# Mean and root of x made beside each stage's measuring; first context group loaded a stage earlier

## The edit

`moments_of` does the VectorE part of the header for any slice of tiles, and `root_of` takes the root with a power of -0.5 on GpSimd. Tiles 0 to 7 get theirs inside the memory stage, tiles 8 to 63 inside the l0 ffn's first pair, between GpSimd's `hid` and `mid` low parts; from then on each pair's new moments are made one pair later in the same place, and the last eight tiles in the l1 xattn. The load of `lw` moves into the buffer of h1, behind its last reader. The first context group is loaded in the l0 ffn, ScalarE normalises before it copies K, and in the l1 ffn ScalarE normalises the first chunk while GpSimd's low part of the weights waits for the maximum.

```diff
@@ -143,6 +143,26 @@
         act.activation(delta, spread, ACT.Sqrt).then_inc(rooted, 1)
 
     return moments, root, normalized
+
+
+def moments_of(dve, m, tiles, sem, count):
+
+    s6, mean, delta, spread = m.S6[:, tiles], m.mean[:, tiles], m.delta[:, tiles], m.spread[:, tiles]
+    mean_e, m2_e, mean_o, m2_o = (s6[:, :, k] for k in (1, 2, 4, 5))
+    dve.tensor_tensor(mean, mean_e, mean_o, ALU.add)
+    dve.tensor_tensor(delta, mean_e, mean_o, ALU.subtract)
+    dve.tensor_tensor(spread, m2_e, m2_o, ALU.add).then_inc(sem, 1)
+    dve.wait_ge(sem, count + 1)
+    dve.tensor_scalar(mean, mean, 0.5, None, ALU.mult)
+    dve.scalar_tensor_tensor(delta, delta, 0.25, delta, ALU.mult, ALU.mult)
+    dve.tensor_scalar(spread, spread, 1.0 / P, 1e-5, ALU.mult, ALU.add).then_inc(sem, 1)
+    dve.wait_ge(sem, count + 2)
+    dve.tensor_tensor(spread, spread, delta, ALU.add).then_inc(sem, 1)
+
+
+def root_of(pool, m, tiles):
+
+    return pool.tensor_tensor(m.rstd[:, tiles], m.spread[:, tiles], m.minus_half[:, 0:tiles.stop - tiles.start], ALU.pow)
 
 
 def normed(dve, m, dst, t, src=None):
@@ -489,6 +509,7 @@
         FOUR, AFTER = 4, 12
         groups = [(n, n + 8) for n in range(0, NT - 8, 8)] + [(NT - 8, NT - 4), (NT - 4, NT)]
         head2, halved = st.sb("head2", [P, 2]), st.sem("halved")
+        first_tiles, half_set, first_moments, first_root = slice(0, 8), st.sem("half_set"), st.sem("first_moments"), st.sem("first_root")
         cover, eye_bf = st.sb("cover", [P, P], BF16), st.sb("eye_bf", [P, S], BF16)
         qx, ctxT = [st.sb(f"qx{j}", [P, 2, 2, S]) for j in range(3)], st.two("ctxT", [P, FOUR, P])
         spread_q = [[st.sb(f"spread_q{j}_{part}", [P, H, S], F32R) for part in ("hi", "lo")] for j in range(2)]
@@ -504,6 +525,7 @@
              "ready", "spread", "lined", "z_made", "scored", "exped", "weighed", "mixed", "kept", "reduced", "floored",
              "powered", "var_made", "capped", "logged", "rooted", "squared", "erred", "refined", "scaled", "weighted",
              "added"))
+        measured = st.sem("measured")
         z = [m.B[0][:, j * CH:j * CH + CH] for j in range(2)]
         s_banks = m.A_all[:].rearrange("p (n c) -> p n c", n=4)
         out_bank = [m.B[1][:, j * CH:j * CH + CH] for j in range(2)]
@@ -568,6 +590,7 @@
                         .then_inc(weighted, 1)
 
                 line(0)
+                pool.memset(m.minus_half[:], -0.5).then_inc(half_set, 1)
                 pool.wait_ge(halved, 1)
 
                 def step(u):
@@ -576,6 +599,10 @@
                         when((u + 7) // FOUR, line, NT // FOUR)
                     quad_at(u, 6, scale)
                     quad_at(u, 7, weight)
+                    if u == 24:
+                        pool.wait_ge(first_moments, 3)
+                        pool.wait_ge(half_set, 1)
+                        root_of(pool, m, first_tiles).then_inc(first_root, 1)
 
                 each_step(step)
 
@@ -627,7 +654,8 @@
                 def measure(g, n, k):
                     dve.wait_ge(added, g + 1)
                     for t in range(g * FOUR, g * FOUR + FOUR):
-                        dve.bn_stats(m.S6[:, t, :], m.X[:, t, :])
+                        last = dve.bn_stats(m.S6[:, t, :], m.X[:, t, :])
+                    last.then_inc(measured, 1)
 
                 dve.tensor_tensor(head2[:], m.head4[:, 0:2], m.head4[:, 2:4], ALU.add).then_inc(halved, 1)
                 dve.memset(cover[:], 0.0).then_inc(ready, 1)
@@ -646,6 +674,9 @@
                     group_at(u, 5, refine)
                     quad_at(u, 8, add)
                     quad_at(u, 9, measure)
+                    if u == 22:
+                        dve.wait_ge(measured, 2)
+                        moments_of(dve, m, first_tiles, first_moments, 0)
 
                 each_step(step)
 
@@ -766,6 +797,7 @@
         self.wq, self.wk, self.wv, self.wo = (sb(f"x{n}", [P, P]) for n in ("wq", "wk", "wv", "wo"))
         self.bq, self.bk, self.bv = (sb(f"x{n}", [P, 1]) for n in ("bq", "bk", "bv"))
         self.bo, self.rows = sb("xbo", [1, P]), sb("xrows", [P, NB], I32)
+        self.ctxT = sb("xctxT", [P, 4, P])
         self.l0f_in = [nc.alloc_semaphore(f"early_l0f{n}") for n in range(2)]
         self.l1x_in = nc.alloc_semaphore("early_l1x")
 
@@ -787,6 +819,7 @@
         sp.dma_start(self.bv[:], d["l1x_bv"][0:1, :].rearrange("o c -> c o")).then_inc(self.l1x_in, 16)
         for b in range(2):
             sp.dma_start(self.rows[b * S:b * S + S], d["l1x_mask"]).then_inc(self.l1x_in, 16)
+        sp.dma_start(self.ctxT[:], d["ctxT"][:, 0:4]).then_inc(self.l1x_in, 16)
 
 
 def l0_ffn(nc, m, d, own):
@@ -797,7 +830,8 @@
     e = m.early
     w1, w2, h1, h2, w3, s, s3 = e.w1, e.w2, e.h1, e.h2, e.w3, e.s, e.s3
     BLOCK, NBL = 32, 9 * P // 32
-    lw, big, inv = sb("lw", [P, 9 * P]), sb("big", [P, NBL]), sb("inv", [P, NBL])
+    lw = h1.rearrange("p n k -> p (n k)")[:, 0:9 * P]
+    big, inv = sb("big", [P, NBL]), sb("inv", [P, NBL])
     lq = lw
     blocks = lambda x: x[:].rearrange("p (n k) -> p n k", k=BLOCK)
     CHUNK_PAIRS = NCH // 2
@@ -805,7 +839,10 @@
     PRODUCTS = ((HI, HI), (HI, LO), (LO, HI))
     plain = lambda x: x.bitcast(F32)
     with Stage(nc, "l0f") as st:
-        norm_moments, norm_root, normalized = norm_header(m, st, NT)
+        rest = slice(8, NT)
+        pair = lambda it: slice(it * 8, it * 8 + 8)
+        rest_moments, rest_root, pair_measured, pair_moments = (
+            st.sem(n) for n in ("rest_moments", "rest_root", "pair_measured", "pair_moments"))
         both = lambda name, shape: [st.sb(f"{name}_{part}", shape, F32R) for part in ("hi", "lo")]
         w1s, w2s = both("w1", [P, F * P]), both("w2", [P, F * P])
         h1s, h2s = both("h1", [P, F, F * P]), both("h2", [P, F, F * P])
@@ -828,8 +865,9 @@
         with nc.Block() as block:
             @block.sync
             def _(sp):
-                sp.dma_start(lw[:], d["l1f_w"]).then_inc(loaded, 16)
                 e.load_l1x(sp, d)
+                sp.wait_ge(h_lo, 1)
+                sp.dma_start(lw, d["l1f_w"]).then_inc(loaded, 16)
 
             @block.gpsimd
             def _(pool):
@@ -854,6 +892,13 @@
                     for j in range(2):
                         for o in range(F):
                             hid_low(it, j, o)
+                    if it == 0:
+                        pool.wait_ge(rest_moments, 3)
+                        for first in range(8, NT, 8):
+                            root_of(pool, m, slice(first, first + 8)).then_inc(rest_root, 1)
+                    else:
+                        pool.wait_ge(pair_moments, 3 * it)
+                        root_of(pool, m, pair(it - 1))
                     for j in range(2):
                         for o in range(F):
                             mid_low(it, j, o)
@@ -942,7 +987,6 @@
 
             @block.scalar
             def _(act):
-                norm_root(act)
                 def copy_x(it, j):
                     act.wait_ge(turned[j], past(it + 1))
                     act.copy(xs[j][HI][:], banks[j][1]).then_inc(x_hi[j], 1)
@@ -994,7 +1038,6 @@
 
             @block.vector
             def _(dve):
-                norm_moments(dve)
                 def x_low(it, j):
                     dve.wait_ge(x_hi[j], past(it + 1))
                     dve.tensor_tensor(xs[j][LO][:], banks[j][1], plain(xs[j][HI][:]), ALU.subtract).then_inc(x_lo[j], 1)
@@ -1012,9 +1055,12 @@
 
                 def update(it, j):
                     dve.wait_ge(scaled_y[j], past(it + 1))
-                    add_tiles(dve, m, added[j], it + 1, it, it * 8 + 4 * j, y[j][:].rearrange("p (t w) -> p t w", t=TPC))
+                    return add_tiles(dve, m, added[j], it + 1, it, it * 8 + 4 * j,
+                                     y[j][:].rearrange("p (t w) -> p t w", t=TPC))
 
                 def norm_x(it, j):
+                    if it:
+                        dve.wait_ge(rest_root, 7)
                     dve.wait_ge(turned[j], past(it))
                     normed_chunk(dve, m, xn[j], it * 8 + 4 * j).then_inc(normed_x[j], 1)
 
@@ -1035,9 +1081,14 @@
                     for j in range(2):
                         for o in range(F):
                             hide(it, j, o)
+                    if it == 0:
+                        moments_of(dve, m, rest, rest_moments, 0)
                     if it > 0:
                         for j in range(2):
-                            update(it - 1, j)
+                            last = update(it - 1, j)
+                        last.then_inc(pair_measured, 1)
+                        dve.wait_ge(pair_measured, it)
+                        moments_of(dve, m, pair(it - 1), pair_moments, 3 * (it - 1))
                     if it + 1 < CHUNK_PAIRS:
                         for j in range(2):
                             norm_x(it + 1, j)
@@ -1274,7 +1325,7 @@
         if projected:
             e = m.early
```

(54 more changed lines are left out.)

## The computation

```python
def _layernorm(x, axis=-1, eps=1e-05):
    m = jnp.mean(x, axis=axis, keepdims=True)
    v = jnp.var(x, axis=axis, keepdims=True)
    return (x - m) / jnp.sqrt(v + eps)
# l0 xattn (gated memory), l0 ffn (gated: silu(x w1) * (x w2), then h1, h2, w3 with gelu), l1 xattn (16 heads),
# l1 ffn (quantised; its scales come from the maximum of |norm(x)|), then l2 and l3 in the same manner
```

## Where the time went without the edit

| | before |
|---|---|
| time, median of 3 (lowest to highest) | 1658.38 us (1651.38 to 1669.7) |
| profiled execution: time | 1669.85 us |
| profiled execution: span, slowest of 8 cores | 1668.1 us (cores 1639.7 to 1668.1) |
| granted TensorE clock, mean, of 8 cores | 0.903 to 0.931 |
| busy: PE, DVE, ACT, POOL | 85%, 55%, 52%, 36% |
| first instruction of l0 ffn, l1 xattn, l1 ffn | 266.2, 781.2, 1077.3 us |

### Profiler output for the unedited kernel

The page is one execution under the profiler, slowest core; times in us unless marked ns, Lnnn a source line. Parts: engine busy times, 40 slices in busy tenths (PEclk is TensorE's granted clock), DMA queues, the critical chain, the costliest instruction groups (busy, mean ns, idle before and its releaser), DMA issues. The chain is left out here.

```text
span 1668.1 us, 34095 instructions; the slowest of 8 cores (1639.7 to 1668.1 us)
## 1 busy us (share of the span) xinstructions
PE 1412.0 (85%) x13783; PEld 1061.1 (64%) x13783; DVE 916.1 (55%) x1773; ACT 860.1 (52%) x1499; POOL 594.1 (36%) x632
## 2 busy tenths in 40 slices
PE   5789995999999999998899999699970778497686
PEld 4456664888888888886676666477750555255363
DVE  6535566132132132132688888779798666474473
ACT  6634445354354354352887777432986432263361
POOL 5046656245252252250332333273000400182471
PEclk9768887999999999998999999989995789598798
DMA  6111120000000000000000000000202420000000
GB/s 181 48 27 31 31 79 23 1 1 0 1 1 0 1 1 1 1 1 13 21 16 20 15 21 10 2 1 1 114 19 94 124 79 1 13 2 14 13 9 19
DMA packets 33415, 43.75 MB, mean 26 GB/s; under 512 B 15422, under 2 KB 22380, under 8 KB 32492
## 3 DMA queue, kind: packets, MB, share of 16 engines
q1 hardware_dynamic: 32108, 41.47, 8.4%
q10 hardware_dynamic: 1152, 0.11, 0.1%
HBM read 34.25 MB, written 5.24 MB: 24 GB/s over the span
## 5 line engine op out<-in xcount | busy, mean ns | idle before, releaser
L1011 DVE TENSOR_TENSOR early_w<-A,early_s 128x512 f32<-128x512 f32 x16 | 11.1, 692 | 327.6 <-PE A L917 327.6
L841 POOL TENSOR_TENSOR l0f_hid_lo<-l0f_value,l0f_hid_hi 128x512 fp32r<-128x512 f32 x64 | 85.6, 1345 | 208.6 <-ACT l0f_hid_hi L958 206.1
L1703 POOL TENSOR_TENSOR l1x_kx<-l1x_kT,l1x_head_of 128x512 f32<-128x512 f32 x64 | 66.6, 1040 | 186.6 <-PE A L1873 147.2
L846 POOL TENSOR_TENSOR l0f_mid_lo<-l0f_value,l0f_mid_hi 128x512 fp32r<-128x512 f32 x64 | 82.5, 1290 | 78.2 <-ACT l0f_mid_hi L965 78.2
L1734 DVE TENSOR_REDUCE l1x_top<-A 128x16 f32<-128x1024 f32 x64 | 78.2, 1222 | 33.7 <-PE A L1873 33.7
L589 DVE TENSOR_TENSOR memory_cT<-A,memory_decay 128x512 f32<-128x512 f32 x64 | 44.2, 690 | 77.3 <-PE A L715 77.2
L726 PE MATMUL B<-vd,memory_cT 64*64 64x68 f32 x2048 | 86.6, 244 | 0.0
L726 PEld LDWEIGHTS B<-vd,memory_cT 64*64 64x64 f32 x2048 | 77.0, 153 | 13.1 <-issue 13.1
L1940 PE MATMUL B<-l1x_vd,l1x_pT 128*64 128x54 f32 x2048 | 73.2, 224 | 10.9 <-ACT l1x_vd L1816 10.5
L1831 ACT ACTIVATE l1x_prob<-l1x_prob,l1x_scale 128x1024 f32<-128x1024 f32 x64 | 73.5, 1149 | 15.3 <-DVE l1x_prob L1739 13.6
L1940 PEld LDWEIGHTS B<-l1x_vd,l1x_pT 128*64 128x64 f32 x2048 | 65.7, 138 | 22.4 <-ACT l1x_vd L1816 13.6
(11 more groups left out here) (549 smaller groups left out, 4224.3 us busy)
## 6 DMA issues: line engine op xcount, KB each, us to landing
l1f_spill<-l1f_work SPq DMA_DIRECT2D x6, 768.0 KB, 3.3
X<-in_x SPq DMA_DIRECT2D x16, 256.0 KB, 10.7
gates_ctxT<-in_ctxT SPq DMA_DIRECT2D x4, 1024.0 KB, 6.3
memory_ctxT<-in_ctxT SPq DMA_DIRECT2D x16, 256.0 KB, 2.7
l1x_ctxT<-in_ctxT SPq DMA_DIRECT2D x16, 256.0 KB, 2.6
l1f_after_x<-l1f_spill SPq DMA_DIRECT2D x4, 768.0 KB, 7.2
early_h<-in_l0f_h SPq DMA_DIRECT2D x2, 1024.0 KB, 9.1
l1f_after_low<-l1f_spill SPq DMA_DIRECT2D x2, 768.0 KB, 8.0
```

Source lines behind the costliest of these rows:

```text
L841: pool.tensor_tensor(hid[j][LO][:, o], value[j][:, o], plain(hid[j][HI][:, o]), ALU.subtract)\
L846: pool.tensor_tensor(mid[j][LO][:, o], value[j][:, o], plain(mid[j][HI][:, o]), ALU.subtract)\
L1703: pool.tensor_tensor(kx[t % 2][:], k[:, :, None, :].broadcast_to([P, 2, E, S]), head_of_4[:, None, :, None].broadcast_to([P, 2, E, S]), AL ...
```

## On the chip

The kernel needs nearly the same time, 0.36% less.

| | before | after |
|---|---|---|
| time, median of 20 (lowest to highest) | 1654.11 us (1650.22 to 1669.7) | 1648.6 us (1644.01 to 1662.97) |
| ratio after to before, 95% interval | | 0.9964 (0.995 to 0.9977) |
| profiled execution: spans of the 8 cores | 1639.7 to 1668.1 us | 1635.3 to 1645.4 us |
| busy PE, DVE, ACT, POOL | 85%, 55%, 52%, 36% | 85%, 57%, 52%, 38% |
| GpSimd busy; VectorE busy | 594.1; 916.1 us | 617.4; 931.8 us |

The change makes the kernel 0.36% faster, 6.0 us of 1654, with 3.8 to 8.3 us inside the interval. The forecast was 1653 from a median of 1658.4, a gain of 5.4 us.

The account below looks back on a forecast made before the run. TensorE, busy 85%, was taken as the bound, with gains only where it waits at three stage entries: 2.2 + 3.4 + 2 - 1.7 - 0.5 = 5.4 us, giving 1653 us, between 1643 and 1662.

Parts of the forecast that it names:

- Entry of the l0 ffn: Start of the l0 ffn: with mean and rstd at hand, VectorE normalises at once instead of 2.3 us in; 2.2 us saved.
- Entry of the l1 xattn: Start of the l1 xattn: ScalarE's table load, four normalisations and K copy end at 784.8 instead of 788.3; 3.4 us saved.
- Entry of the l1 ffn: Start of the l1 ffn: rstd multiplication falls from 1.77 to a quarter us, GpSimd loses the first chunk; about 2 us saved.
- TensorE waits 1 to 2 us for GpSimd's seven roots: First pair of the l0 ffn: roots of 12.6 to 14.1 us plus four low parts end at 312.6, wanted at 310.4.
- Memory stage, 0.5 us: Memory stage: a few small VectorE instructions and one more root cost perhaps 0.5 us.
- The slack at the roots: First pair of the l0 ffn: the forecast's sum charged 1.7 us for TensorE's wait on GpSimd's roots.

## Review

### Why the prediction was right

The main cause of the 0.36% is that three stage entries became shorter, by 7.5 us together; half of that is the entry of the l1 xattn, 15.87 to 12.20 us. Against it, 3.1 us were lost inside the stages. The forecast was a gain of 5.4 us; measured were 6.0 us (3.8 to 8.3), and the stretches of the traces add up to 4.4. The total was right, but two of its terms were mis-sized and what comes back later was missing.

- *Entry of the l0 ffn, 2.2 us saved,* as VectorE can normalise at once. Right in kind, 1.81 us in size.
- *Entry of the l1 xattn, 3.4 us saved.* Right: 3.67 (the forecast's times for the turn of x, 788.3 and 784.8 us, differ by 3.5, not by the 3.4 that it took). The forecast took the chain in which ScalarE copied K and only then normalised, and the runs show that to be the bound. With the first context group loaded in the stage and K copied first, but without any header, the entry took 15.7 us, as before the change; with the header alone put back, 14.4. So the header was hidden behind the load, and its removal pays only once the load and the copy are out of the way: 0.2 us alone, 1.5 for the load and order alone, 3.7 together. Load and order were not tried apart. The Trainium skill ("ScalarE: Activation LUTs", "What ACT_TABLE_LOAD costs") gives about 1283 ns for a table load of any set; the trace agrees with 1.28 us, and with the header back two of them stood ahead of the first normalisation.
- *Entry of the l1 ffn, about 2 us saved.* Right: 1.35 + 0.71 = 2.1. The multiplication went from 1.77 to 0.29 us, as GpSimd's subtraction moved behind it. The Trainium skill ("SBUF — State Buffer", "SBUF: two separate sides") describes the port pair that VectorE and GpSimd share as an exclusive lock, held for the whole instruction; the trace agrees here, and in the l0 ffn, where VectorE's additions of 128x56 took 1.37 us each beside GpSimd's 1.3 us subtractions, against 0.27 for 128x64 with GpSimd idle. The wait has to come with the first chunk on ScalarE: with the wait but the first chunk on GpSimd, entry and first product together took 1 us longer than before the change.
- *TensorE waits 1 to 2 us for GpSimd's seven roots in the first pair of the l0 ffn.* This step failed: it did not wait (21.95 us from the first h1 to the first h2 product, against 21.92). The term was the length of a root, stretched from 1.006 us for four columns to 1.8 to 2.0 for eight; it took 1.64, so seven took 11.25 us and not 12.6 to 14.1. They started 0.8 us later than the forecast had them, and still TensorE found the fourth low part ready as it came to it. The path itself was right: with the roots made twice, TensorE waited 11.0 us, so the first seven had used the slack up to within 0.3 us.
- *Memory stage, 0.5 us.* Too small: 1.03 us. VectorE's seven small instructions came in front of the weighing of the next tile, some of them drawn out beside a running GpSimd instruction (1.11 us for an addition of 128x8, 0.20 at the l1 xattn's entry); with moments and root taken out of that stage it was as fast as before the change.
- *Missing: what comes back.* The l1 xattn took 1.04 us longer from its first scores to its last output projection. The second turn and Q projection ran either at 0.63 and 1.1 to 1.7 us or, at half clock, at 1.09 and 2.07; three of eight cores had the long pair before, seven of eight after. That the half clock costs this time is shown: unused matmuls in TensorE's gaps gave every core the short pair and 3.9 us in all. Why more cores had it after the change stays open. It does not need the shorter entry: with the first context group loaded in the stage and K copied first, the entry was as long as before the change, and still seven of eight cores had the long pair and the rest of the stage took 282.67 us, against 282.73 in the changed kernel and 281.69 before. Nor is the share fixed: with the moments and the root of tiles 0 to 7 moved out of the memory stage, and nothing different in the l1 xattn, it was five of eight. In the l1 ffn another 0.9 us were lost, of which 0.6 are a stretch that takes 86.6 or 88.2 us by whether the clock falls to 0.50 at its start: three of eight cores took the longer one before, six of eight after, and four to seven of eight in the five other kernels with the same l1 ffn. That this share follows from the change is not shown, as the kernel before has one trace.
- A wait can also take the clock down: in the l0 ffn, the 11 us for the doubled roots took it to 0.50, and the stretch behind grew by 2.0 us. The Trainium skill ("TensorE: Matmul & The Clock Gate", "HAM oscillation — how this bites in real kernels") says that waits between matmuls take TensorE's clock down again; the trace agrees there.

The slack at the roots (+1.7), against the memory stage (-0.5) and the two give-backs (-2.0), cancelled for the most part: it is by this, and so by luck, that the sum came out as near as it did. What is not accounted for is the 1.6 us between the stretches' 4.4 and the measured 6.0, which lies inside the interval.

### What to carry to other kernels

Before a header is taken off a stage's entry, look for what else ends at the same point: here the load and a copy hid it, and only with both out of the way did the header's removal pay. Work put into another engine's gap is free as long as what follows it on that engine is still ready when it is wanted, and costs its full length beyond (11.0 of 11.2 us here, and 2.0 more by the clock); measure an instruction at the size it will have before the gap is called too small. Where TensorE starts a stage with sparse work, look at its clock, and on every core, as one core can show the exception: making that work dense gave 3.9 us, as much as the whole change to that entry.

### What the runs showed of the hardware

- A power of -0.5 on GpSimd takes 1.006 us for 128x4 and 1.64 us for 128x8: by these two sizes about 0.16 us a column and 0.37 fixed, an estimate.
- At the l1 xattn's entry the granted clock came back from 0.50 only some time behind the first matmul: before the change after 12 to 13 us on five cores and 19 to 20 on three, after it 12 us on one and 19 to 20 on seven. TensorE was busy for 73 to 81% of that time. With its gaps filled it came back after 6 to 10 us on all eight. In the l0 ffn, where products follow without gaps, matmuls went from 0.63 to 0.40 us 4.4 us behind the first product.
- One and the same stretch of a kernel can have two lengths: 86.6 or 88.2 us in the l1 ffn, by whether the clock fell to 0.50 for some 3 us behind a short pause of TensorE.
- A wait of 11 us in the middle of dense work took the clock to 0.50 and cost 2.0 us more behind it.
- A normalisation of 128x128 on VectorE, 0.34 us as a rule, took 9.87 us on three of eight cores with the roots made twice, beside a row of GpSimd instructions. It was off the path there.
